# Order of the last four row tiles between the recurrence and the experts, and the buffers they use

**Trace summary.** One profiled execution on the slowest core, in us unless ns is written; L12 is line 12 of the kernel. 1 busy time (PEld: TensorE's weight loads), 2 busy tenths in 40 slices (PEclk: granted clock), 3 DMA queues, 4 the chain that ended last, 5 costly groups with the idle time before them and its releaser, 6 DMA issues.

```text
span 1030.9 us, 16676 instructions
## 1 busy us (share of the span) xinstructions
PE 896.9 (87%) x4352; PEld 653.6 (63%) x4353; DVE 823.2 (80%) x1348; ACT 530.8 (51%) x1000; POOL 744.6 (72%) x465
## 2 busy tenths in 40 slices
PE   6787556679999899989999999889999999998993
PEld 2333244556666566656666565659988999897993
DVE  5787899999999899989999616766989979898000
ACT  3767734456665666656665322135544555454551
POOL 1536699889999899989993101148877798787873
PEclk9788666789999999999999989989999999999998
DMA  6467832482228522562210410254767667684433
GB/s 205 152 248 287 341 104 87 158 294 77 70 63 307 181 81 82 208 239 80 82 61 31 155 52 11 91 174 113 225 162 215 179 186 221 156 243 94 79 61 41
DMA packets 70259, 151.94 MB, mean 147 GB/s; under 512 B 7601, under 2 KB 24881, under 8 KB 64578
## 3 DMA queue, kind: packets, MB, share of 16 engines
q1 hardware_dynamic: 59682, 126.78, 35.5%
q0 software_dynamic: 10528, 24.65, 11.9%
HBM read 112.61 MB, written 38.80 MB: 147 GB/s over the span
## 4 chain that ended last, share of the span: by engine, by line
PE 47%; DVE 24%; issue 16%; POOL 5%; DMA 4%; ACT 2%; DVEq 1%; SPq 0%; POOLq 0%; ACTq 0%
PE bank L694 7%; PE bank L798 6%; PE bank L800 6%; PE bank L799 6%; DVE bank L1430 6%; PE bank L713 6%; DVE gs L1444 4%; PE bank L640 4%; PE bank L569 3%; DVE e_gu_lo L1595 2%; DMA m_u<-u_scratch 2%; DVE e_gu_hi L1594 2%; PE bank L787 1%; DVE h_p L1430 1%; PE bank L596 1%
## 5 line engine op out<-in xcount | busy, mean ns | idle before, releaser
L1236 POOL TENSOR_TENSOR dbu<-bcs,m_w 128x2048 f32<-128x2048 f32 x64 | 295.6, 4620 | 20.1 <-DMA u_scratch<-p_u 8.5
L974 ACT ACTIVATE bank<-m_dt,c_a 128x512 f32<-128x512 f32 x256 | 171.7, 686 | 166.4 <-DVE gs L1444 166.2
L1430 DVE TENSOR_TENSOR_SCAN bank<-bank,dbu 128x512 f32<-128x512 f32 x192 | 229.7, 1215 | 11.3 <-issue 6.5
L694 PE MATMUL bank<-ws_gu,f_xnT 128*128 128x352 f32 x576 | 191.3, 473 | 2.0 <-ACT f_hT L996 2.0
L640 PE MATMUL bank<-ident,gs 128*128 128x128 f32 x768 | 132.5, 304 | 52.0 <-DVE gs L1444 44.1
L640 PEld LDWEIGHTS bank<-ident,gs 128*128 128x128 f32 x768 | 96.4, 154 | 105.8 <-DVE gs L1444 82.9
L694 PEld LDWEIGHTS bank<-ws_gu,f_xnT 128*128 128x128 f32 x576 | 106.6, 197 | 49.0 <-issue 5.0
L798 PE MATMUL bank<-e_gu_hi,e_xT_hi 128*128 x376 | 130.0, 346 | 7.1 <-POOL e_xT_lo L1298 5.0
L1444 DVE TENSOR_TENSOR gs<-bank,bcs 128x512 f32<-128x512 f32 x192 | 126.9, 667 | 0.0
L800 PE MATMUL bank<-e_gu_hi,e_xT_lo 128*128 x376 | 121.8, 324 | 0.0
L799 PE MATMUL bank<-e_gu_lo,e_xT_hi 128*128 x376 | 121.8, 324 | 0.0
(11 more groups left out here) (176 smaller groups left out, 1688.2 us busy)
## 6 DMA issues: line engine op xcount, KB each, us to landing
bcs<-bc_scratch SPq DMA_DIRECT2D x32, 1024.0 KB, 9.0
e_gu<-in_wgu SPq DMA_DIRECT2D x16, 1408.0 KB
e_dn<-in_wdn SPq DMA_DIRECT2D x16, 512.0 KB
out_rows<-xt SPq DMA_DIRECT2D x18, 256.0 KB, 2.1
p_x<-in_x SPq DMA_DIRECT2D x4, 1024.0 KB, 6.8
u_scratch<-p_u SPq DMA_DIRECT2D x4, 1024.0 KB, 4.4
silu_z_scratch<-p_sz SPq DMA_DIRECT2D x4, 1024.0 KB, 5.6
dt_scratch<-p_dt SPq DMA_DIRECT2D x4, 1024.0 KB, 4.4
```

The lines of the kernel that those rows point to most:

```text
L694: last = mm(dst[:, 0:I], lhs[t], ws_gu[:, t, off:off + I], start=t == 0, stop=t == KH - 1)
L974: f(HS[k % RING_H][:], m_dt[:, q % 2, :], ACT.Exp, scale=c_a[:, q, n:n + 1]).then_inc(exp_done, 1)
L1236: g.tensor_tensor(part_, Bs[:, gr * GRP:(gr + 1) * GRP, :], w, ALU.mult).then_inc(dbu_ready, 1)
L1430: v.tensor_tensor_scan(to, h, dbu[:, n, :], 0.0, ALU.mult, ALU.add).then_inc(scan_done, 1)
```

**Starting point.**

| what | before |
|---|---|
| time, median of 3 (range) | 1036.01 us (1034.84 to 1038.16) |
| span of the profiled execution | 1030.9 us (its own device time is not listed beside it; all three times are in the range above) |
| TensorE busy over the span | 896.9 us (87%) |
| VectorE busy | 823.2 us (80%) |
| GpSimd busy | 744.6 us (72%) |
| ScalarE busy | 530.8 us (51%) |
| chain that ended last | TensorE 47%, VectorE 24%, issue 16%, GpSimd 5%, DMA 4%, ScalarE 2% |
| mean granted TensorE clock | 0.933 of full speed |

**Computes.**

```python
x = x + xattn(ctx_1024, layernorm(x), ...)     # the scan: state = state*dA + (d*u)*b ; y = sum_n(state*c)
h = layernorm(x)                               # [2048, 512]
logits = h @ gate_w.T                          # [2048, 16], the router
scores = softmax(logits); topk_w, topk_idx = top_k(scores, 2)
y = sum over the 2 chosen experts of topk_w * (silu(h @ wg[e]) * (h @ wu[e])) @ w_down[e]
y = y + (silu(h @ sg) * (h @ su)) @ shared_down   # 704 inner columns
x = x + y
```

**Patch.** The last four row tiles get a buffer of their own, `xr`, carved from spare space, and are loaded in one go; the routers of the tail write a corner of the bank that held the scan's sums (`LGT`), and their copies read it; turns and routers are placed between pieces of the feed-forward of the row tiles ahead; the feed-forwards run half a tile further ahead of the ranking and of the table: nine pieces of `first + 3` ahead of the ranking, four pieces of the last (`NT + 1`) ahead of the table. VectorE's residual add of `first + 3` moves into the chain after the ranking. On ScalarE one hidden copy goes ahead of the wait for the table.

```diff
+FIRST = NT - TB
...
+        LGT = bank[3][:, 0:NE]
...
-        beyond = sb("beyond", [P, BEYOND])
+        xr = sb("xr", [P, TB, H])
+        sb("beyond", [P, BEYOND - TB * H])
+
+        def row_of(f):
+
+            if isinstance(f[0], int) and f[0] >= FIRST + 2:
+                return xr[:, f[0] - FIRST - 2, :]
+            return xt[:, (f[1] + 2) % 4, :]
...
-            first = NT - TB
-            sp.wait_ge(out_stored, 1 + first * 16)
-            for q in range(2):
-                xt_load((first + q, q), B - 1)
+            first = FIRST
+            sp.wait_ge(x1_stored, B * DT * 16)
+            for q in range(TB):
+                sp.dma_start(xr[:, q, :], x1_d[(first + q) * P:(first + q + 1) * P, :]).then_inc(xt_loaded[q], 16)
             out_store((first, 0))
-            sp.wait_ge(out_stored, 1 + (first + 1) * 16)
-            xt_load((first + 2, 2), B - 1)
             sp.wait_ge(ymm_done, B * STEPS)
             load_gu(0, 0)
             xn_store((first, 0))
+            xn_store((first + 1, 1))
+            load_dn(0)
             out_store((first + 1, 1))
-            sp.wait_ge(out_stored, 1 + (first + 2) * 16)
-            xt_load((NT - 1, TB - 1), B - 1)
-            load_dn(0)
-            for q in range(1, TB):
+            for q in range(2, TB):
                 xn_store((first + q, q))
...
+            def tail_router(f):
+
+                pe.wait_ge(y_taken, B * DT)
+                pe.wait_ge(xnT_copied, 1 + f[0])
+                pe.wait_ge(lg_copied, 1 + f[0])
+                for t in range(KH):
+                    last = mm(LGT, f_xnT[:, (f[1] + 3) % 4, t * P:(t + 1) * P], c_gate[:, t, :], start=t == 0, stop=t == KH - 1)
+                last.then_inc(lg_ready, 1)
+
             def shared(f, routed, residual=False):
 
                 at = (f[1] + 2) % 4
...
                 for q in range(DT):
                     slot(b, q, True)
 
-            def whole(f, routed):
-                for piece in shared(f, routed):
+            def run(pieces):
+                for piece in pieces:
                     piece()
 
-            first = NT - TB
-            for piece in shared((first, 0), first)[SPLIT:]:
-                piece()
-            whole((first + 1, 1), first)
-            for q in range(TB - 1):
-                xn_turn((first + q, q), B * DT)
-                router((first + q, q), first + q + 1, first + 2)
-            whole((first + 2, 2), NT - 1)
-            xn_turn((NT - 1, TB - 1), B * DT)
-            router((NT - 1, TB - 1), NT, NT - 1)
-            router((NT, 0), NT, NT - 1)
-            whole((first + 3, 3), NT + 1)
+            first = FIRST
+            rows = {f: shared((f, f % TB), first) for f in range(first, NT + 2)}
+            DOWN = SPLIT + len(IT)
+            run(rows[first][SPLIT:])
+            tail_router((first, 0))
+            run(rows[first + 1][:SPLIT - 1])
+            xn_turn((first, 0), B * DT)
+            run(rows[first + 1][SPLIT - 1:DOWN])
+            xn_turn((first + 1, 1), B * DT)
+            run(rows[first + 1][DOWN:])
+            tail_router((first + 1, 1))
+            run(rows[first + 2][:2])
+            xn_turn((first + 2, 2), B * DT)
+            run(rows[first + 2][2:4])
+            tail_router((first + 2, 2))
+            run(rows[first + 2][4:6])
+            xn_turn((first + 3, 3), B * DT)
+            run(rows[first + 2][6:SPLIT - 1])
+            tail_router((first + 3, 3))
+            run(rows[first + 2][SPLIT - 1:DOWN])
+            tail_router((NT, 0))
+            run(rows[first + 2][DOWN:])
+            run(rows[first + 3][:SPLIT - 1])
 
             pe.wait_ge(rt_mask, 1)
             ms = r_ms[:, :, :].rearrange("p t e -> p (t e)")
             mm(RANK[:, 0:NT * NE], upper[:], ms, start=True, stop=True).then_inc(rt_rank, 1)
             mm(TOT[:, 0:NT * NE], ones[:], ms, start=True, stop=True).then_inc(rt_rank, 1)
-            whole((NT, 0), NT + 1)
+            run(rows[first + 3][SPLIT - 1:])
+            run(rows[NT])
+            run(rows[NT + 1][:4])
...
-            rest = shared((NT + 1, 1), NT + 1)
-            for piece in rest[:SPLIT - 2]:
-                piece()
+            run(rows[NT + 1][4:SPLIT - 1])
             x_turn(0, 0, 16)
-            for piece in rest[SPLIT - 2:]:
-                piece()
+            run(rows[NT + 1][SPLIT - 1:])
...
+            tail_lg_copy((first, 0))
             gate((first + 1, 1), 0)
             gate((first + 1, 1), 1)
             xn_of(0)
+            xn_of(1)
             hT_copy((first + 1, 1), 0)
+            xnT_of(0)
             hT_copy((first + 1, 1), 1)
-            xnT_of(0)
-            xn_of(1)
-            lg_copy((first, 0))
             xnT_of(1)
             xn_of(2)
-            lg_copy((first + 1, 1))
+            xn_of(3)
+            tail_lg_copy((first + 1, 1))
+            gate((first + 2, 2), 0)
             xnT_of(2)
-            xn_of(3)
-            lg_copy((first + 2, 2))
-            whole((first + 2, 2))
+            gate((first + 2, 2), 1)
+            tail_lg_copy((first + 2, 2))
             xnT_of(3)
-            lg_copy((NT - 1, TB - 1))
-            lg_copy((NT, 0))
+            hT_copy((first + 2, 2), 0)
+            tail_lg_copy((first + 3, 3))
+            hT_copy((first + 2, 2), 1)
+            tail_lg_copy((NT, 0))
             act.wait_ge(rt_max, 1)
             f(r_e[:], r_e[:], ACT.Exp).then_inc(rt_exp, 1)
             whole((first + 3, 3))
...
+            hT_copy((NT + 1, 1), 0)
             act.wait_ge(tables_ready, 1)
             x_copy(0, 0)
-            hT_copy((NT + 1, 1), 0)
...
-            for q in range(TB - 1):
+            for q in range(TB):
                 rstd((first + q, q))
             swish((first + 1, 1))
-            rstd((NT - 1, TB - 1))
...
             add_shared((first, 0))
-            for q in range(TB - 1):
+            for q in range(TB):
                 row_stats((first + q, q), B - 1 + q)
-            for q in range(TB - 1):
+            for q in range(TB):
                 row_offset((first + q, q))
             for c in range(2):
                 hidden((first + 1, 1), c)
             split(0, 0, None, (0,))
             add_shared((first + 1, 1))
             split(0, 0, None, (1,))
-            row_stats((NT - 1, TB - 1), B - 1 + TB - 1)
-            row_offset((NT - 1, TB - 1))
             whole((first + 2, 2))
 
 
...
                                        r_ixf[:, :, c:c + 1].to_broadcast(by_tile), ALU.is_equal)
             link(last)
             v.tensor_tensor(r_ms[:], r_m[:, 0], r_m[:, 1], ALU.add).then_inc(rt_mask, 1)
-            whole((first + 3, 3))
+            for c in range(2):
+                hidden((first + 3, 3), c)
 
             dve.wait_ge(rt_rank, 2)
             v.memset(r_res[:], 1.0)
...
             link(v.tensor_tensor(r_base[:], r_end[:], r_nt[:], ALU.subtract))
             link(v.tensor_scalar(r_base[:], r_base[:], float(P), None, ALU.mult))
             v.reduce_sum(t_exp[:, 0:UNITS], r_te, AX.X)
+            add_shared((first + 3, 3))
```

More of the change, by code:

```diff
@@ L441, in out_store @@
                 sp.wait_ge(down_added, 1 + f[0] + 1)
-                sp.dma_start(out[bass.ds(f[0] * P, P), :], xt[:, (f[1] + 2) % 4, :]).then_inc(out_stored, 16)
+                sp.dma_start(out[bass.ds(f[0] * P, P), :], row_of(f)).then_inc(out_stored, 16)
             def slot(b, q, rows, last=False):
@@ L1001, in xn @@
                 act.wait_ge(xnT_ready, 1 + j[0] - (isinstance(j[0], int) and j[0] > 0))
-                f(f_xn[:, j[1] % 2, :], xt[:, j[1], :], ACT.Identity, scale=f_rs[:, j[1]:j[1] + 1], bias=f_nm[:, j[1]:j[1] + 1]).then_inc(xn_ready, 1)
+                tail = isinstance(j[0], int) and j[0] >= FIRST
+                f(f_xn[:, j[1] % 2, :], (xr if tail else xt)[:, j[1], :], ACT.Identity, scale=f_rs[:, j[1]:j[1] + 1], bias=f_nm[:, j[1]:j[1] + 1]).then_inc(xn_ready, 1)
             def join(b):
@@ L1031, in lg_copy, with tail_lg_copy @@
                 f(logits[:, bass.ds(fx[0], 1), :].rearrange("p a e -> p (a e)"), LG, ACT.Copy).then_inc(lg_copied, 1)
+            def tail_lg_copy(fx):
+                act.wait_ge(lg_ready, fx[0] + 1)
+                f(logits[:, fx[0], :], LGT, ACT.Copy).then_inc(lg_copied, 1)
             def row_out(fx):
@@ L1458, in gated, with stats @@
                 v.tensor_tensor(m_x[:, par], m_x[:, par], TP[:].rearrange("p (t j) -> p t j", t=TB), ALU.add).then_inc(x1_ready, 1)
-            def stats(j, jb):
+            def stats(j, jb, rows=xt):
                 at = j[1]
@@ L1464, in stats @@
                     dve.wait_ge(row_joined, min(jb + 1, B - 1) if isinstance(jb, int) else jb + 1)
-                v.bn_stats(f_st[:, at, :], xt[:, at, :]).then_inc(tstat_done, 1)
+                v.bn_stats(f_st[:, at, :], rows[:, at, :]).then_inc(tstat_done, 1)
             def spread(j, past):
@@ L1485, in row_stats @@
             def row_stats(j, past):
-                stats(j, B - 1)
+                stats(j, B - 1, xr)
```

(2 more changed lines are left out.)

**After the run.** Change in run time: -1.4%.

The changed kernel took 1020.67 us (median of 4, 1017.55 to 1025.69) where the kernel before took 1037.09 us in the same comparison: ratio 0.9855, 95% interval 0.9818 to 0.9891, so 11 to 19 us faster. A second set of runs of the same kernel gave 1022.86 us against 1035.53 us, ratio 0.9867 (0.9847 to 0.9887). All 8 single times of it average 1022.3 us, the 17 of the kernel before beside them 1035.6 us: 13.3 us.

A forecast was written before the change was run, and what follows sets the result against it. TensorE, with hand-offs between engines as its gaps, was taken to bound the tail; about 6 us before the table plus up to 4 after it, 10 in sum, less 1.5 for new waits, gave 1027.5 us, range 1023.5 to 1033.5.

The forecast's parts named there:

- The table ends about 6 us earlier: Tail before the table, on TensorE: 84 us of work plus 4.8 for four pieces, ending at 654.5 instead of 660.80 us.
- Up to 4 us more after the table: Between table and first unit: the first gather goes at once and VectorE needs 18 us where it took 22.
- VectorE's pace: After the table VectorE sets the pace: weight splits of 5.4 and 10.7 us, hidden products 1.0, last add 0.7; 18 us.
- The deduction of 1.5 us for new waits: Taken off the 10 us sum, as gathers and the next expert's weights now load together: 1.5 us.
- The way to a slower end: Late norms stall the tail's new order too: table about 4 us later, end at 1040 us; slower by over 0.3%: 0.06.

**Why the prediction was right in its direction and too small.**

The prediction was 1027.5 us with a range down to 1023.5; measured were 1020.67 us, and 1022.86 us in a second set. The direction and the place were right: the tail, by TensorE. The size was not.

The main cause of the gain: turns and routers of the last four tiles no longer stand together between whole feed-forwards, where TensorE waited 0.69 us for ScalarE's copy at each of four turns and its clock then fell. With that part alone the kernel before took 1025.71 us (ratio 0.9908), and with that part alone undone the changed kernel took 1033.09 us (ratio 0.9976). The granted clock from 586 to 617 us was 0.83 to 0.88 in the four traces that group them, and 1.00 in the four that spread them. By the rows of one trace of the kernel before, these waits and one of 0.36 us for the logits come to 3.1 us, and the slower rows behind them to about 5 us: two feed-forwards' 32 matmuls at 11.79 and 11.06 us for 9.63, and five router groups of 6.4 us together for 4.8.

- **"The table ends about 6 us earlier"** is the step that failed, by its size. It took the work between the end of the sums and the table's end for 84 us, and 4.8 us for the four pieces of the last feed-forward that the change puts ahead of the table. With these behind the table again the kernel needed 82.27 us from the end of the sums to the table's end, with about 1 us of waits in it, so the work was nearer 81. The excess lies in the small groups: the 84 leave 12.6 us for transposes, turns, routers and ranking (84 less 26 for the down projections, 38 for the inner ones and 7.4 for the table), and by their starts in that trace they take about 10, as the length of each row overlaps the next by some 0.16 us. With the pieces the table ended 86.16 us after the sums, 9.0 us sooner than in the first trace of before.
- **The yardstick** was one trace of the kernel before, with 119.16 us from the end of the sums to the first expert unit. A second trace of the same kernel had 121.58 us: a down projection ahead of the table took 8.02 us there for 5.32, and the last one, behind the table, 5.42 us for 8.31. Against the mean of the two, 120.4 us, the changed kernel's 106.8 and 106.4 are 13.8 us sooner. That is about the difference of all times, 13.3 us.
- **"Up to 4 us more after the table"** came out in that stretch and was still not a gain of its own. From the table's end to the first unit it took 23.4 us in the mean of two traces of before and 20.4 in two of after. But the four pieces that bring it delay the table: put behind it again, the kernel took 1021.13 us, the same, and the first unit began 1.6 us sooner, though the first gather went 7.3 us behind the table instead of 0.9. Put ahead alone, in the kernel before, they gave 1037.15 us (ratio 1.0020). VectorE's pace was named rightly: its 18 us measured 18.9, and the first unit starts 1.22 us behind its last add. What its split waits for is the second expert's weights, a load issued only when the table is there, 7.20 us in the chain of waits, or, with the pieces behind, the last up half.
- **The deduction of 1.5 us for new waits** was the wrong way for the tail before the table, where no wait over half a microsecond is left. Behind the table the wait for the weights did come, with 0.69 us of VectorE. TensorE's idle time ahead of the first unit grew as well, from 2.04 and 3.71 us in two traces of before to 6.43 and 4.88, but that is the wait for VectorE's last add, which came sooner after the table than before.
- **The way to a slower end**, late norms that stall the new order, did not come about with the change. Without the own buffer a late normalised row does show: 1.14 us at one turn.

Of the clock: where TensorE waited at turns and ran routers of 16 columns, groups of eight routers took up to 1.89 us and the 32 matmuls after them 11.1 to 12.7 us; without those waits 0.96 and 9.6. The Trainium skill, on the page "TensorE: Matmul & The Clock Gate", in the section "What's actually happening", says that the array runs at a halved rate unless activity releases it. The traces agree: router groups at half speed, and a mean grant of 0.83 to 0.88. They add that here the engine was mostly busy when it fell: 27.5 of 31 us of that stretch were recorded as busy in the first trace of before. No run takes away the waits and leaves the routers together, or the other way round, so which of the two lets the clock fall at that place is not shown. Behind the ranking, where no router stands, the down projection behind waits of 1.06 and 1.6 us was slow in three traces (8.02, 7.02 and 6.67 us) and not in a fourth (5.32).

What stays open: the units took 350.7 and 351.4 us in the two traces of the changed kernel and 346.1 and 348.8 in the two of before. Both traces of the changed kernel come from the longest executions of their sets, so the runs don't tell whether some of the gain is given back there as a rule. And what the change gains beyond the new places of turns and routers, some 4 us of 13.3, goes with the own buffer, the earlier stores and the earlier ranking together.

**What to carry to other kernels.**

Short matmuls that each wait for another engine's copy belong between dense matmuls of other rows: in this kernel the waits went, and the clock stayed up for the dense ones; look for equal groups of matmuls with unequal durations, and at what ran just ahead of the longer ones. Work pulled ahead of a step shared by all is only worth what the stretch behind it really waits for; test by moving it alone, in both directions. And take the base from two traces where a stretch has waits in it.

**What the runs showed of the hardware.**

The same program's tail took 2.4 us more in one execution than in another: a down projection behind waits of 1.06 and 1.6 us ran at the lower clock in one (8.02 us for 5.32), and a later one in the other (8.31 us for 5.42). The order without most of these waits came out within 0.4 us in two traces. The end of the recurrence, whose work none of these kernels changes, lay between 564.32 and 570.49 us in eight traces, so a span says little of a tail. The second expert's 1.4 MB of weights landed in 7.20 us beside two gathers.
